# One signal per normalised row, and 18 identity products in place of 22 at the head of a slot

**Profile.** How to read it: one execution, slowest core, us unless ns; L and a number is a source line. 1 busy time by engine, 2 the same in 40 slices (tenths; PEclk the granted TensorE clock), 3 DMA queues, 4 the chain that set the end, 5 groups by cost and what they waited for, 6 DMA issues and landing times.

```text
span 1493.0 us, 24942 instructions
## 1 busy us (share of the span) xinstructions
PE 1310.4 (88%) x9856; PEld 930.1 (62%) x9856; DVE 1050.0 (70%) x2824; ACT 826.5 (55%) x1362; POOL 161.0 (11%) x167
## 2 busy tenths in 40 slices
PE   0899997799889998889979999778997999977995
PEld 0577765566567676556646777565655777655663
DVE  4687865477788786457778878546878878654776
ACT  3466763455546766354637666535555567634562
POOL 3000000042120000004211000002422000000003
PEclk9999999999999999999999999999999999999998
DMA  5000000000000000000000000000000000000000
GB/s 180 1 1 1 1 8 23 2 1 1 8 22 1 1 1 29 2 1 1 1 8 22 1 1 8 22 3 1 1 8 22 1 1 1 8 9 2 1 1 15
DMA packets 13680, 15.66 MB, mean 10 GB/s; under 512 B 2158, under 2 KB 10748, under 8 KB 13436
## 3 DMA queue, kind: packets, MB, share of 16 engines
q1 hardware_dynamic: 12508, 8.82, 2.1%
q10 hardware_dynamic: 1056, 5.24, 0.9%
HBM read 11.97 MB, written 2.10 MB: 9 GB/s over the span
## 4 chain that ended last, share of the span: by engine, by line
PE 55%; DVE 25%; ACT 13%; issue 2%; POOL 2%; DVEq 0%; POOLq 0%
PE ps L506 20%; PE ps L501 11%; PE ps L511 5%; PE ps L512 5%; DVE xn L1101 4%; ACT kf L963 4%; DVE stats L1063 4%; PE ps L625 2%; PE ps L496 2%; PE ps L629 2%; DVE x L1356 2%; ACT kf L891 2%; PE ps L614 2%; DVE mvar L1070 2%; DVE num L1203 1%
## 5 line engine op out<-in xcount | busy, mean ns | idle before, releaser
L454 POOL TENSOR_TENSOR rstd<-veps,HALF 128x4 f32<-128x4 f32 x35 | 43.3, 1238 | 1248.7 <-DVE veps L1088 1084.9
L517 PE MATMUL ps<-CONST 128*128 128x128 f32 x1440 | 177.4, 279 | 0.0
L517 PEld LDWEIGHTS ps<-CONST 128*128 128x128 f32 x1440 | 171.5, 196 | 4.4 <-issue 3.5
L1133 DVE TENSOR_REDUCE smax<-ps 128x16 f32<-128x2048 f32 x32 | 73.3, 2289 | 110.6 <-PE ps L591 110.6
L506 PE MATMUL ps<-mr,WE 128*128 128x512 f32 x256 | 132.6, 600 | 0.0
L506 PE MATMUL ps<-mk,W 128*128 128x512 f32 x256 | 120.6, 615 | 5.4 <-DVE mk L1116 5.4
L501 PE MATMUL ps<-W,kf 128*128 128x128 f32 x1024 | 125.2, 275 | 0.0
L501 PEld LDWEIGHTS ps<-W,kf 128*128 128x128 f32 x1024 | 119.5, 192 | 3.0 <-issue 3.0
L1356 DVE SCALAR_TENSOR_TENSOR x<-ps,gt,x 128x128 f32<-128x128 f32 x352 | 98.8, 343 | 17.4 <-PE ps L501 17.2
L511 PE MATMUL ps<-hp,W 128*128 128x512 f32 x192 | 106.2, 636 | 0.9 <-ACT hp L828 0.9
L512 PE MATMUL ps<-hp,WREST 128*128 128x512 f32 x192 | 100.8, 607 | 0.0
(11 more groups left out here) (182 smaller groups left out, 2651.4 us busy)
## 6 DMA issues: line engine op xcount, KB each, us to landing
W<-wl ACTq DMA_DIRECT2D x4, 832.0 KB, 5.7
x<-xs SPq DMA_DIRECT2D x8, 256.0 KB, 3.3
ctxs<-ctxT SPq DMA_DIRECT2D x8, 256.0 KB, 3.3
kf<-bias_rows SPq DMA_DIRECT2D x8, 256.0 KB, 2.7
out<-xn SPq DMA_DIRECT2D x8, 256.0 KB, 2.2
WE<-we ACTq DMA_DIRECT2D x1, 1536.0 KB, 9.2
ROWB<-rows SPq DMA_DIRECT2D x1, 268.0 KB, 5.4
kf<-wx ACTq DMA_DIRECT2D x1, 192.0 KB, 7.6
```

What stands on the lines that cost most here:

```text
L517: nc.tensor.matmul(ps[s][:, bank, 0:P], IDENT, IDENT, start=True, stop=True)
L1133: nc.vector.tensor_reduce(smax[s][:, :, 0:GROUPS], ps[s][:, :, :].rearrange("p g (t k) -> p g t k", k=P), AX.X, ALU.max).then_inc(sig["s_m ...
```

**Starting point.**

| | before |
|---|---|
| median of three runs | 1494.22 us (1492.9 to 1498.05) |
| the profiled execution, its own time | 1494.93 us |
| span of the profiled execution | 1493.0 us |
| mean granted TensorE clock | 0.972 |
| TensorE matmul busy | 1310.4 us (88%) |
| VectorE busy | 1050.0 us (70%) |
| ScalarE busy | 826.5 us (55%) |
| share of the chain that ended last | TensorE 55%, VectorE 25%, ScalarE 13% |

**Reference program.**

```python
for l in range(L):                       # 4 layers
    h = layernorm(x, ln1_w[l], ln1_b[l])
    hh = time_shift(h)
    xk = h * tmk[l] + hh * (1 - tmk[l])  # xv and xr likewise
    k = xk @ Wk[l].T                     # v and the receptance likewise
    x = x + (sr * wkv(time_decay[l], time_first[l], k, v)) @ Wo[l].T
    h = layernorm(x, ln2_w[l], ln2_b[l])
    hh = time_shift(h)
    xk = h * cmk[l] + hh * (1 - cmk[l])
    xr = h * cmr[l] + hh * (1 - cmr[l])
    kf = square(relu(xk @ Wck[l].T))
    x = x + sigmoid(xr @ Wcr[l].T) * (kf @ Wcv[l].T)
x = layernorm(x + x0)                    # then attention, norm, experts, norm
```

**Change tried.** VectorE raises the signal `xn` after every row instead of after every four. TensorE waits for the signal of each row ahead of that row's transpose instead of once ahead of the four. In the slots with both mixings, the first of each pair aside, 18 identity products stand where 22 stood. No arithmetic of the result changes.

```diff
--- before.py
+++ after.py
@@ -77,7 +77,7 @@
 
 ADDED = dict(
     {name: 16 for name in ("x_loaded", "ctx_loaded", "stored")}, bias_loaded=32,
-    var=2 * LAYERS + 2 + ROUNDS, xn=2 * LAYERS + 1, rows_out=1,
+    var=2 * LAYERS + 2 + ROUNDS, xn=ROWS * (2 * LAYERS + 1), rows_out=1,
     **{name: 2 * LAYERS + 1 + ROUNDS for name in ("xT", "h")},
     **{name: LAYERS for name in ("r_ready", "k_ready", "v_ready", "sr", "kp", "den", "inv", "rwkv", "wo",
                                  "mixed2", "cr", "sig", "cv")},
@@ -491,8 +491,11 @@
             @block.tensor
             def _(pe):
                 for p in range(PAIRS):
-                    def transposes(s, src, bank):
+                    def transposes(s, src, bank, xn_rows=None):
+
                         for b in range(ROWS):
+                            if xn_rows is not None:
+                                pe.wait_ge(sig["xn"][s], xn_rows + b + 1)
                             last = nc.tensor.transpose(ps[s][:, bank, b * P:(b + 1) * P], src[s][:, b, :], IDENT)
                         return last
 
@@ -518,15 +521,16 @@
 
                     def turned_rows(p, s, l):
                         if l:
-                            pe.wait_ge(sig["xn"][s], past("xn", p) + 2 * l)
+                            rows = past("xn", p) + ROWS * (2 * l - 1)
                         else:
+                            rows = None
                             if p:
                                 pe.wait_ge(sig["ahead_xn"][s], p)
                             else:
                                 pe.wait_ge(sig["first_xn"][s], 1)
                             if p:
                                 pe.wait_ge(sig["h_out"][s], past("h_out", p))
-                        transposes(s, xn if l else first_xn, 0).then_inc(sig["xT"][s], 1)
+                        transposes(s, xn if l else first_xn, 0, rows).then_inc(sig["xT"][s], 1)
 
                     def key(p, s, l):
                         pe.wait_ge(sig["h"][s], past("h", p) + 2 * l + 1)
@@ -563,8 +567,7 @@
                         token_major(s, ctxs[s], WXH[:, 2, :], 3).then_inc(sig["vT"][s], 1)
 
                     def turned(s):
-                        pe.wait_ge(sig["xn"][s], past("xn", p) + 2 * LAYERS)
-                        transposes(s, xn, 0).then_inc(sig["xT"][s], 1)
+                        transposes(s, xn, 0, past("xn", p) + ROWS * (2 * LAYERS - 1)).then_inc(sig["xT"][s], 1)
 
                     def queries(s):
                         pe.wait_ge(sig["h"][s], past("h", p) + 2 * LAYERS + 1)
@@ -633,7 +636,7 @@
 
                     for time_mix, channel_mix in slots(p):
                         if channel_mix and time_mix:
-                            keep_turning(time_mix[0], 3 if time_mix[1] else 0, 22 if time_mix[1] else 4)
+                            keep_turning(time_mix[0], 3 if time_mix[1] else 0, 18 if time_mix[1] else 4)
                         elif channel_mix:
                             keys_and_values(0)
                             keep_turning(1, 3, 12)
@@ -643,8 +646,7 @@
                         if channel_mix:
                             c, m = channel_mix
                             v = LAYER_W * m
-                            pe.wait_ge(sig["xn"][c], past("xn", p) + 2 * m + 1)
-                            transposes(c, xn, 0).then_inc(sig["xT"][c], 1)
+                            transposes(c, xn, 0, past("xn", p) + ROWS * 2 * m).then_inc(sig["xT"][c], 1)
                             if not time_mix:
                                 turned(0)
                         if time_mix:
@@ -694,7 +696,7 @@
 
                     def turned_tokens(s, j):
                         if j == 0:
-                            pe.wait_ge(sig["xn"][s], past("xn", p) + 2 * LAYERS + 1)
+                            pe.wait_ge(sig["xn"][s], past("xn", p) + ROWS * (2 * LAYERS + 1))
                         else:
                             pe.wait_ge(sig["x_new"][s], past("x_new", p) + j)
                         transposes(s, x if j else xn, 0).then_inc(sig["xT"][s], 1)
@@ -1090,6 +1092,7 @@
 
                     def normed(s, dst, src):
 
+
                         norms[s] += 1
                         if norms[s] > 2 * LAYERS:
                             dve.wait_ge(sig["rstd"][s], rooted(s, p) + norms[s] - 2 * LAYERS)
@@ -1098,9 +1101,9 @@
                         else:
                             dve.wait_ge(sig["root"][s], slot_rooted(s, p) + norms[s] - (1 if p and s == 0 else 0))
                         for b in range(ROWS):
-                            last = nc.vector.tensor_scalar(dst[s][:, b, :], src[s][:, b, :], mvar[s][:, b, 0:1],
-                                                           rstd[s][:, b:b + 1], ALU.subtract, ALU.mult)
-                        return last
+                            nc.vector.tensor_scalar(dst[s][:, b, :], src[s][:, b, :], mvar[s][:, b, 0:1],
+                                                    rstd[s][:, b:b + 1], ALU.subtract, ALU.mult).then_inc(
+                                sig["xn"][s], 1)
 
                     def vecs(name, l):
                         return VECS[:, VEC[name] + l:VEC[name] + l + 1]
@@ -1235,19 +1238,19 @@
                         if time_mix:
                             s, l = time_mix
                             if l:
-                                normed(s, xn, x).then_inc(sig["xn"][s], 1)
+                                normed(s, xn, x)
                             elif p == 0:
                                 first_normed(s)
                         if channel_mix:
                             c, m = channel_mix
                             if p and m == 0:
                                 dve.wait_ge(sig["stored"][c], past("stored", p))
-                            normed(c, xn, x).then_inc(sig["xn"][c], 1)
+                            normed(c, xn, x)
                             if p and (c, m) == (0, 0):
                                 round_normed(1, 1, p - 1)
                                 rounds_joined(1, p - 1)
                             if not time_mix:
-                                normed(0, xa, x).then_inc(sig["xn"][0], 1)
+                                normed(0, xa, x)
                         if channel_mix:
                             back(c, m, 2)
                             mix(c, m, mk, "cmk").then_inc(sig["mixed2"][c], 1)
@@ -1377,7 +1380,7 @@
                         variances(s, x, RMS_EPS, rms=True)
 
                     bias_parts(1)
-                    normed(1, xa, x).then_inc(sig["xn"][1], 1)
+                    normed(1, xa, x)
                     maxima(0, 1)
                     maxima_to_blocks(0, 1)
                     for b in range(1, ROWS):
```

**Estimate beforehand.** The prediction took one chain through the slots, not one busy engine, to bound the kernel. 28 to 32 heads at 0.4 us gave 11 to 13 us; 12 us off 1494.2 made 1482.2 us, range 1478.5 to 1487.5.

**After the run.** The edit hardly moved the run time (-0.38%).

Over 22 runs each the kernel took 1490.09 us (1478.92 to 1495.38) with the change and 1493.99 us (1491.14 to 1500.64) before it: ratio 0.9962, 95% interval 0.9949 to 0.9975. By the medians that is faster by 3.9 us; the ratio makes it 5.7 us (3.7 to 7.6). Either is a third to a half of the 12 us that were forecast.

A forecast was written before the change was run, and what follows sets the result against it.

The forecast's parts named there:

- 0.4 us per head: At a slot head, three of stream c's transposes run during VectorE's norms and `hp` ends sooner: key products start 0.4 us earlier.
- 28 to 32 heads, 12 us: Seven heads per pair, four pairs, plus each pair's first slot with the same wait: 11 to 13 us, 12 us taken.
- The gain is carried into the next slot: Behind the key products, products, ScalarE and VectorE all hang on their start, so each head's 0.4 us carries over.
- The clock as the way to lose: At the slot heads, about 1 us more TensorE idleness might lower the clock: about 1510 us; chance of slower 0.05.
- Signals in attention and experts: Signals per row in the attention and expert parts should bring nothing, since TensorE has other work there.

**Why the prediction was wrong.**

The prediction was 1482.2 us, 1478.5 to 1487.5; the time is 1490.09 us. Its direction was right, and so was its account of a single head. It counted four heads too many, and its sum left out what TensorE's clock would take back where VectorE sets the pace.

- **"0.4 us per head": right.** The forecast was that three of stream c's transposes would leave the chain and that the shorter fill would let `hp` of stream s end in time. The middle slots (from slot 2's key products to slot 7's) went from 21.64 to 21.27 us, 0.37 us each, and both parts of the change are needed: with the signals per row and the old 22 products the slots stay at 21.64 us, with one signal and 18 products they are at 21.60.
- **"28 to 32 heads, 12 us": too high by 2 to 3 us.** The forecast took seven heads per pair with the shorter fill and up to four more that share only the wait. The diff shortens the fill at six per pair, and TensorE's 192 matmuls fewer are four products at each of 24 heads. 24 heads at 0.37 us are 8.9 us. With the idle stretches of TensorE filled in both kernels, and their mean clocks both at 0.990, the change brings 9.7 us (1481.96 to 1472.26). The head in the first slot of a later pair gives nothing, since VectorE sets the pace there: 16.39 us from its norms to its last product of `num`, before and after.
- **"The gain is carried into the next slot": the step that failed.** The forecast treated work that becomes ready earlier as time won everywhere, and put nothing into its sum for places where another engine sets the pace. In that first slot of each later pair TensorE got 0.4 us ahead of VectorE, because the signals per row let its transposes start earlier, and idled longer ahead of its output product, which reads VectorE's `num`, 1.93 to 2.06 us in place of 1.57 to 1.74. In all three pairs the granted clock was at 0.50 to 0.52 (1.2 GHz) for 3.4 us behind that wait, where it had been 1.00, and at the first of them 16 matmuls took 3.22 us for 1.95. **This is the main cause of the missing time:** six identity products put into these three waits and nothing else brought the changed kernel from 1490.09 to 1482.53 us, with the three falls gone, and the same six products in the kernel before left it at 1494.08 us (without them: 1493.8). With the signals per row alone, and the old fill, the falls are there too and the kernel takes 1500.19 us against 1493.32 before. In the traces each of these slots takes 26.09 us from its key products to the next slot's, and 24.52 us with the six products: 1.57 us lost at each place, 4.7 us in all. The forecast missed by 8.1 us by the medians (12 less 3.9): the heads are 2.3 to 3.1 us of it (12 less 9.7 or 8.9), the clock at these three places 4.7 us, and what is left is well within the noise: the gain's interval is 3.7 to 7.6 us.
- **The clock as the way to lose: named, but put in the wrong place and at 1 in 20.** It was feared for the heads. Those kept a granted clock of 1.00, with TensorE busy for the whole 6 us. The mean clock over the runs, 0.971 before and 0.968 after, fell because of stretches elsewhere.
- **Signals in attention and experts, "should bring nothing": no cost found.** With the idle stretches filled, the attention and experts of the first three pairs take 571.8 us without the change and 569.5 with it. VectorE's eight norms take 2.14 us with a signal on each, and its busy time grew by 1.3 of 1050 us.

The Trainium skill, page "TensorE: Matmul & The Clock Gate", section "Terms", prices throttled time as the time times one minus the granted share. By that, three stretches of 3.4 us at half clock cost an estimated 5.1 us; the traces have 4.7 us here, so they agree.

The same page of the Trainium skill, section "Part 1: The HAM clock gate (the "warmup" mystery)", says that the gate's bookkeeping does not restart with a kernel, so that the moment of a switch differs from run to run. No run here shows that bookkeeping itself. A time that moves with the clock from run to run, as it would bring, is there: the change's 22 runs spread over 16.5 us, the three fastest (1478.92 to 1482.14 us) at mean clocks of 0.969 to 0.975, the three slowest (1494.3 to 1495.38) at 0.962 to 0.965.

Still open is which of the waits in attention and experts lose the clock in a given run. From slot 7 to the next pair's slot 0 the changed kernel's trace took 4.9 us less in pair 1, at a granted clock of 0.99 for 0.97, and 3.9 us more in each of pairs 2 and 3, at 0.93 for 0.96 and 0.95 for 0.97. With the idle stretches filled these differences are gone or smaller (190.2 and 190.2 us in pair 1, 190.5 and 190.1 in pair 2, 191.2 and 189.2 in pair 3), so they are mostly the clock's; whether the change or chance moved it there, no run tells. Nor is it settled why 18 products with one signal per four rows are 2.9 us slower than before, at a mean clock of 0.969 for 0.971.

**What to carry to other kernels.**

When a change lets TensorE reach a wait earlier, look at every wait where another engine sets the pace: there the gain becomes idle time, and the clock behind it may fall. Price a head or a wait with the granted clock of the stretch after it, not of the stretch itself, and where a wait grows, put throwaway products into it, as many as fit and no more: the old fill of 22 at the heads kept the whole gain of the signals per row away (21.64 us per slot, against 21.27 with 18). To judge a change of a few microseconds, compare both kernels once more with TensorE's idle stretches filled, which brings both to nearly the same clock (0.990 and 0.990 here).

**What the runs showed of the hardware that was not expected.**

- A wait of TensorE that grows by 0.2 to 0.4 us can cost several times as much. Ahead of the output product in the first slot of a later pair, waits of 1.57 to 1.74 us (kernel before) and 1.59 to 1.68 us (18 products with one signal per four rows) had no fall of the clock behind them in any of six places; waits of 1.93 to 2.06 us (kernel after) and 1.90 to 1.98 us (signals per row with 22 products) had one in all six. In the changed kernel each fall cost 1.57 us.
- The length of a wait does not decide it alone. In the experts of the kernel before, TensorE waits for `x` in the same place of the first three pairs, 1.97, 1.98 and 1.97 us. Behind the first two the granted clock is 0.56 and 0.52 over 3.4 us, behind the third it is 1.00.
- Identity products that nobody reads, put into waits of 1.3 to 4.2 us, made the kernel before 11.4 us faster, 1493.32 to 1481.96 us, though TensorE does 446 matmuls more (9856 to 10302).
